# Mixture-of-experts combine: gated rows added into the output by accumulating scatters instead of a table of results

## What was changed

The gates are computed per batch during routing and travel with the packed row in a further column (a row has 130 elements instead of 129); the column that held the row number in "results" holds the token's number. The table "results" and its fills are gone. SyncE stores x (with attention added) to the output during attention. In the expert stage VectorE reads the gates from the packed rows and multiplies ye by them, after the bias; GpSimd's five scatters of an expert go to the output itself with an add as the DMA's operation, and they start only when all scatters of earlier experts have landed. The last stage of loads, products, sums and stores is gone, and the kernel ends when the last scatters have landed.

```diff
--- before.py
+++ after.py
@@ -26,7 +26,7 @@
 HALF = CAP // 2
 SLOTS = E * CAP
 TOKENS = B * T
-ROW = C + 1
+ROW = C + 2
...
     packed = nc.dram_tensor("packed", (SLOTS, ROW), F32, kind="Internal").ap()
 
-    results = nc.dram_tensor("results", (TOPK * TOKENS, C), F32, kind="Internal").ap()
     fill_rows = 8 * P
-    fills = (SLOTS + TOPK * TOKENS) // fill_rows
+    fills = SLOTS // fill_rows
     x_tiles = x_in.rearrange("b (t p) c -> p b t c", p=P)
...
-                sp.wait_ge(s_empty, 2)
+                sp.wait_ge(s_empty, 3)
                 for i in range(SLOTS // fill_rows):
                     sp.dma_start(packed[i * fill_rows:(i + 1) * fill_rows, :].rearrange("(p r) c -> p r c", p=P),
                                  empty[:, :, :]).then_inc(s_fill, 16)
-                for i in range(TOPK * TOKENS // fill_rows):
-                    sp.dma_start(results[i * fill_rows:(i + 1) * fill_rows, :].rearrange("(p r) c -> p r c", p=P),
-                                 empty[:, :, 0:C]).then_inc(s_fill, 16)
...
                 with sp.Fori(0, B - 1) as b:
+                    sp.wait_ge(s_x2, b + 1)
+                    settle(sp, s_mark)
+                    sp.dma_start(out_tiles[:, bass.ds(b, 1), :, :].rearrange("p b t c -> p (b t) c"),
+                                 x[:, bass.ds(b * TPB, TPB), :]).then_inc(s_out, 16)
                     sp.wait_ge(s_scat, b * (16 * TPB * TOPK) + 16 * TPB * TOPK)
                     sp.sem_inc(s_sent, 1)
+                sp.wait_ge(s_x2, B)
+                sp.dma_start(out_tiles[:, B - 1, :, :], x[:, (B - 1) * TPB:B * TPB, :]).then_inc(s_out, 16)
...
+                g.memset(empty[:, :, C:C + 1], NOWHERE).then_inc(s_empty, 1)
+                g.memset(empty[:, :, C + 1:ROW], 0.0).then_inc(s_empty, 1)
+
+                g.memset(odds[:, 0, :], 1.0)
+                g.iota(xn2[:, :, :, C:C + 1], pattern=[[0, TOPK], [P, TPB], [0, 1]], base=-T, channel_multiplier=1,
...
+                        pool.wait_ge(s_gate, b + 1)
...
+                    v.tensor_tensor(out=gap[:, :], in0=best[:, :, 1], in1=best[:, :, 0], op=ALU.subtract).then_inc(s_gap, 1)
...
                     dve.wait_ge(s_rank, b + 1)
+                    dve.wait_ge(s_odds, b * 2 + 2)
+                    v.scalar_tensor_tensor(out=shares[:, 0:TOPK, :], in0=rank[:, :, :], scalar=float(CAP),
+                                           in1=odds[:, :, :], op0=ALU.is_lt, op1=ALU.mult)
                     v.scalar_tensor_tensor(out=slot[:, :, :], in0=choices(), scalar=float(CAP),
                                            in1=rank[:, :, :], op0=ALU.mult, op1=ALU.add)
                     v.tensor_scalar(over[:, :, :], rank[:, :, :], float(CAP), float(2 * SLOTS),
                                     ALU.is_ge, ALU.mult).then_inc(s_slot, 1)
                     dve.wait_ge(s_slot, b + 1)
+                    v.tensor_reduce(out=total[:, :], in_=shares[:, :, :].rearrange("p k t -> p t k"), axis=AX.X,
+                                    op=ALU.add).then_inc(s_total, 1)
                     v.tensor_tensor(out=scatter_at[:, :, :], in0=slot[:, :, :], in1=over[:, :, :], op=ALU.add).then_inc(s_at, 1)
-                    for part, values in ((0, best[:, :, 0:TOPK].rearrange("p t k -> p k t")), (TOPK, rank[:, :, :])):
-                        last = v.tensor_copy(routed[:, part:part + TOPK, b * TPB:(b + 1) * TPB] if isinstance(b, int) else
-                                             routed[:, part:part + TOPK, bass.ds(b * TPB, TPB)], values)
-                    last.then_inc(s_routed, 1)
+                    dve.wait_ge(s_total, b + 1)
+                    v.reciprocal(whole[:, :], total[:, :]).then_inc(s_whole, 1)
+                    dve.wait_ge(s_whole, b + 1)
+                    v.tensor_tensor(out=xn2[:, :, :, C + 1], in0=shares[:, 0:TOPK, :],
+                                    in1=whole[:, None, :].to_broadcast([P, TOPK, TPB]), op=ALU.mult).then_inc(s_gate, 1)
...
+                def expert_odds(b):
+
+                    act.wait_ge(s_gap, b + 1)
+                    a.activation(odds[:, 1, :], gap[:, :], ACT.Exp).then_inc(s_odds, 1)
+                    act.wait_ge(s_odds, b * 2 + 1)
+                    a.activation(shares[:, TOPK, :], odds[:, 1, :], ACT.Copy, bias=1e-9, scale=1e-9).then_inc(s_odds, 1)
...
-                def load_rows(b, par):
-
-                    for k in range(TOPK):
-                        src = results_view[:, k, b] if isinstance(b, int) else \
-                            results_view[:, k, bass.ds(b, 1)].rearrange("p b t c -> p (b t) c")
-                        sp.dma_start(tiles_of(rows[k], b), src).then_inc(s_back[par], 16)
-
-                for par in range(2):
-                    sp.wait_ge(s_store[par], 16 * SJ * (E // 2))
-                for par in range(2):
-                    load_rows(par, par)
-                with sp.Fori(0, B // 2 - 1) as k:
-                    for par in range(2):
-                        sp.wait_ge(s_back[par], k * (16 * TOPK) + 16 * TOPK)
-                        settle(sp, s_mark)
-                        load_rows(k * 2 + (par + 2), par)
-                        sp.wait_ge(s_res, k * 2 + (par + 1))
-                        settle(sp, s_mark)
-                        sp.dma_start(out_tiles[:, bass.ds(k * 2 + par, 1)].rearrange("p b t c -> p (b t) c"),
-                                     tiles_of(rows[0], k * 2 + par)).then_inc(s_out[par], 16)
-                for par in range(2):
-                    sp.wait_ge(s_res, B - 1 + par)
-                    sp.dma_start(out_tiles[:, B - 2 + par], tiles_of(rows[0], B - 2 + par)).then_inc(s_out[par], 16)
-                for par in range(2):
-                    sp.wait_ge(s_out[par], 16 * (B // 2))
...
                 pool.wait_ge(s_at, B)
+                pool.wait_ge(s_gate, B)
                 pool.wait_ge(s_rows, B)
                 settle(pool, s_mark)
                 for i in range(TPB):
                     for k in range(TOPK):
                         scatter_row(nc, packed, xn2, scatter_at, s_scat, i, k)
 
-                def scatter(e, par):
-
-                    pool.wait_ge(s_ye, e * 2 + 3)
+                def add_rows(e, par):
+
+                    pool.wait_ge(s_gated, e + 1)
+                    if not isinstance(e, int) or e > 0:
+                        pool.wait_ge(s_store, e * (16 * SJ))
                     settle(pool, s_mark)
                     for j in range(SJ):
-                        g.indirect_dma_start(out=results, out_offset=bass.IndirectOffsetOnAxis(ap=goal[:, par, j:j + 1], axis=0),
-                                             in_=ye[:, par, j, :], in_offset=None, bounds_check=TOPK * TOKENS - 1,
-                                             oob_is_err=False).then_inc(s_store[par], 16)
-
-                with pool.Fori(0, E // 2) as k:
+                        g.indirect_dma_start(out=out_rows, out_offset=bass.IndirectOffsetOnAxis(ap=goal[:, par, j:j + 1], axis=0),
+                                             in_=ye[:, par, j, :], in_offset=None, bounds_check=TOKENS - 1,
+                                             oob_is_err=False, compute_op=ALU.add).then_inc(s_store, 16)
+
+                pool.wait_ge(s_out, 16 * B)
+                for e in range(2):
+                    add_rows(e, e)
+                with pool.Fori(1, E // 2) as k:
                     for par in range(2):
-                        scatter(k * 2 + par, par)
+                        add_rows(k * 2 + par, par)
+                pool.wait_ge(s_store, 16 * SJ * E)
...
-                    v.tensor_copy(of_expert(goals, e), xe[:, par, :, C:ROW].rearrange("p j a -> p (j a)")).then_inc(s_goals, 1)
+                    v.tensor_copy(of_expert(gates, e), xe[:, par, :, C + 1])
+                    v.tensor_copy(of_expert(goals, e), xe[:, par, :, C]).then_inc(s_goals, 1)
...
-                dve.wait_ge(s_routed, B)
-                v.tensor_tensor(out=gap[:, :], in0=routed[:, 1, :], in1=routed[:, 0, :], op=ALU.subtract).then_inc(s_gap, 1)
...
-                dve.wait_ge(s_egap, 1)
-                then(v.tensor_scalar(denom[:, :], egap[:, :], 1.0, None, ALU.add))
-                then(v.reciprocal(gate[0][:, :], denom[:, :]))
-                then(v.tensor_tensor(out=gate[1][:, :], in0=gate[0][:, :], in1=egap[:, :], op=ALU.mult))
-                for k in range(TOPK):
-                    then(v.tensor_tensor(out=tmp[k][:, :], in0=gate[k][:, :], in1=kept[k][:, :], op=ALU.mult))
-                then(v.tensor_tensor(out=denom[:, :], in0=tmp[0][:, :], in1=tmp[1][:, :], op=ALU.add))
-                then(v.tensor_scalar(denom[:, :], denom[:, :], 1e-9, None, ALU.add))
-                then(v.reciprocal(gap[:, :], denom[:, :]))
-                for k in range(TOPK):
-                    then(v.tensor_tensor(out=gate[k][:, :], in0=tmp[k][:, :], in1=gap[:, :], op=ALU.mult))
-                dve.sem_inc(s_gates, 1)
...
                     if not isinstance(e, int) or e > 1:
```

(90 more changed lines are left out.)

## The program it belongs to

```python
x = x + attn(layernorm(x), wqkv, wo, q_norm_w, k_norm_w)      # 16 heads of 64, causal
x = x + ffn(layernorm(x), router_w, router_b, w1, b1, w2, b2)

# ffn: E = 16, k = 2, d = 128, dff = 512, tokens = 4096, capacity = 640
logits = x2d @ router_w.T + router_b
vals, idx = jax.lax.top_k(logits, k)
gates = jax.nn.softmax(vals, axis=-1)
pos = ...                       # place of this choice in its expert's queue
kept2 = (pos < capacity).reshape(tokens, k)
denom = jnp.sum(gates * kept2, axis=-1, keepdims=True)
gates = jnp.where(kept2, gates / (denom + 1e-09), 0.0)
packed = ...                    # (E, capacity, d), rows set at slot = expert * capacity + pos
h = jax.nn.gelu(jnp.einsum('ecd,edf->ecf', packed, w1) + b1[:, None, :], approximate=False)
expert_out = jnp.einsum('ecf,efd->ecd', h, w2) + b2[:, None, :]
gathered = expert_out.reshape(E * capacity, d)[slot]          # clipped
out = (gathered * w).reshape(tokens, k, d).sum(axis=1)        # w: gates of the kept
```

## The kernel as it stood

| | us |
|---|---|
| median of 3 runs | 1210.46 |
| lowest, highest | 1205.25, 1212.99 |
| profiled execution, its own time | 1214.26 |
| its span | 1212.5 |
| PE busy | 1047.3 (86%) |
| DVE, ACT, POOL busy | 759.4, 756.8, 749.4 (63%, 62%, 62%) |

### One profiled run, no edit

How to read it: one execution, slowest core, us unless ns; L and a number is a source line. 1 busy time by engine, 2 the same in 40 slices (tenths; PEclk the granted TensorE clock), 3 DMA queues, 4 the chain that set the end, 5 groups by cost and what they waited for, 6 DMA issues and landing times. The chain is left out here.

```text
span 1212.5 us, 21809 instructions
## 1 busy us (share of the span) xinstructions
PE 1047.3 (86%) x7232; PEld 749.8 (62%) x7232; DVE 759.4 (63%) x1339; ACT 756.8 (62%) x1866; POOL 749.4 (62%) x550
## 2 busy tenths in 40 slices
PE   2889999999999999999999999999999744999960
PEld 2556676666656666666666667666765434989860
DVE  3686767776776687758766766777677322334424
ACT  4567757876787677768776876777677411334323
POOL 4666666786678667856885776677667211455460
PEclk8699999999999999999999999999999875999995
DMA  4910000000000000000000000000000001333327
GB/s 141 339 55 1 1 2 1 5 10 5 0 5 11 3 0 7 12 0 0 9 10 0 0 11 7 0 2 11 5 1 4 9 3 50 99 113 114 112 62 210
DMA packets 54014, 43.37 MB, mean 36 GB/s; under 512 B 4999, under 2 KB 48302, under 8 KB 53696
## 3 DMA queue, kind: packets, MB, share of 16 engines
q1 hardware_dynamic: 49344, 35.07, 9.6%
q0 software_dynamic: 4608, 7.62, 1.8%
HBM read 23.49 MB, written 21.05 MB: 37 GB/s over the span
## 5 line engine op out<-in xcount | busy, mean ns | idle before, releaser
L696 ACT ACTIVATE prob<-bank_s,negm 128x128 f32<-128x128 f32 (+3 forms) x512 | 265.3, 523 | 60.5 <-DVE negm L578 55.8
L434 POOL TENSOR_TENSOR swp<-sc,sinw 128x512 f32<-128x512 f32 x128 | 223.1, 1763 | 121.4 <-DVE sc L635 121.4
L578 DVE TENSOR_REDUCE negm<-bank_s 128x2 f32<-128x256 f32 (+3 forms) x256 | 209.0, 816 | 96.0 <-PE bank_s L832 96.0
L829 PE MATMUL bank_s<-qkT 64*128 64x128 f32 (+3 forms) x1024 | 210.0, 487 | 0.0
L875 PE MATMUL bank_t<-ident,prob 128*128 128x128 f32 x1280 | 188.9, 279 | 11.0 <-DVE probT L568 6.0
L423 POOL TENSOR_TENSOR rstd<-ssv,half 128x16 f32<-128x16 f32 x64 | 186.6, 2916 | 5.0
L717 ACT ACTIVATE raw<-bank_m 128x384 f32<-128x384 f32 x248 | 121.2, 489 | 102.0 <-PE bank_m L854 92.1
L895 PE MATMUL bank_o<-probT,raw 128*64 128x512 f32 (+3 forms) x1024 | 157.5, 450 | 15.8 <-issue 10.5
L875 PEld LDWEIGHTS bank_t<-ident,prob 128*128 128x128 f32 x1280 | 150.2, 143 | 32.1 <-DVE probT L568 25.5
L407 POOL TENSOR_TENSOR rot<-rot,swp 128x1024 f32<-128x1024 f32 x64 | 155.0, 2421 | 5.0
L1117 POOL DMA_INDIRECT results<-ye,goal x80 | 78.1, 976 | 97.0 <-DVE ye L1192 77.2
(11 more groups left out here) (131 smaller groups left out, 1873.5 us busy)
## 6 DMA issues: line engine op xcount, KB each, us to landing
w<-in_w SPq DMA_DIRECT2D x32, 256.0 KB, 3.0
packed<-empty SPq DMA_DIRECT2D x10, 516.0 KB, 6.1
xe<-packed SPq DMA_DIRECT2D x16, 322.5 KB, 4.1
results<-empty SPq DMA_DIRECT2D x8, 512.0 KB, 6.9
rows<-results SPq DMA_DIRECT2D x16, 256.0 KB, 3.7
x<-in_x SPq DMA_DIRECT2D x8, 256.0 KB, 2.8
out<-rows SPq DMA_DIRECT2D x8, 256.0 KB, 3.5
wqkv<-in_wqkv SPq DMA_DIRECT2D x1, 1536.0 KB, 6.9
```

The source lines that it names most:

```text
L434: last = g.tensor_tensor(out=dst[:, :, :, lo:lo + D // 2], in0=src[:, :, :, hi:hi + D // 2], in1=tab[:, :, None, lo:lo + D // 2].to_broadc ...
L578: v.tensor_reduce(out=negm[:, q, :], in_=bank_s[:, q % 2, :, 0:(q + 1) * P], axis=AX.X, op=ALU.max, negate=True).then_inc(s_negm, 1)
L696: return a.activation(prob_tile(h, q), bank_s[:, q % 2, h, 0:(q + 1) * P], ACT.Exp, bias=negm[:, q, h:h + 1], accum_out=psums[:, par, q, h ...
L829: t.matmul(bank_s[:, q % 2, h, 0:keys], qkT[D * h:D * h + D, par, 0, q * P:keys], qkT[D * h:D * h + D, par, 1, 0:keys], start=True, stop=F ...
```

## Measured

The kernel now needs 1.5% more time.

The kernel became slower: 1225.76 us median (1222.37 to 1229.47) against 1209.07 us median (1205.25 to 1212.99), four runs each, a ratio of 1.0152 with a 95% interval of 1.012 to 1.0184. The profiled execution took 1227.9 us with a span of 1226.2 us, where the one before had 1212.5 us.

The account below looks back on a forecast made before the run. It took experts to keep their 9.35 us pace, leaving a scatter tail: from 1170.6 us two cycles of 8.9 us end near 1188.4 us, plus 2 us routing gives 1190.4 us. Predicted 1190 us, range 1183 to 1218 us.

Parts of the forecast that it names:

- the combine stage, some 29 us after the last landing, would go whole: End of the kernel: the remaining 29 us of the 1212.5 us span, overlapped by nothing, are removed entirely.
- the product with the gates would fit VectorE's idle time: Expert stage, VectorE: the multiplication takes about the bias's 0.88 us and fits into 4.19 us idle for a weight load.
- Routing was charged with 2 us: Routing: a few more operations on eight columns per batch, and wider packed rows, add 2 us.
- the scatters of an expert would stand 1.27 us apart: Expert stage, GpSimd: five issues of 0.97 us with 0.30 us between, the last 5.1 us after the first.
- The sum: Expert stage and tail: a cycle is 5.1 us plus landing plus 0.3 us; two cycles plus routing end at 1190.4 us.
- the landing would grow from 2.4 to about 3.5 us: Expert stage, scatter DMAs: an add reads the output row first, so landing takes near 3.5 us, against 2.4 us plain.
- 3.8 us were assumed: Expert stage, GpSimd: from an expert's last scatter start to the next expert's first, landing of 3.5 us plus 0.3 us.
- a cycle of 8.9 us stays under 9.35 us: Expert stage: one expert's issues, landing and wait take 8.9 us, hidden within the 9.35 us from expert to expert.
- the span ends with the last landing: End of the kernel: two cycles of 8.9 us end near 1188.4 us, plus 2 us of routing, with nothing after.
- the forecast span of 1190.4 us: Whole kernel: scatter tail ending near 1188.4 us plus 2 us of routing, 22 us below the span before.
- The case named for the other side: Expert stage: add lands in 6 us or issues dearer; 11.4 us cycles pace sixteen experts from 1039 us; span 1221 us.
- Slower by over 1%: Whole kernel, timed result: chance 0.24, beside 0.62 for faster by over 1% and 0.14 for within 1%.

## Looking back

### Why the prediction was wrong

The main cause first: an indirect DMA that adds takes GpSimd 1.55 us to issue, where a plain scatter of the same 128 rows of 512 bytes takes 0.97 us. Five of them with the wait until they have landed make a cycle of 11.43 us per expert, above the pace at which TensorE delivers experts in the kernel before, 9.35 us in the pair that was read and 9.54 us on average over 13 steps (1037.90 to 1161.86 us); so GpSimd's chain of scatters paces all sixteen experts, and what that costs (36.9 us at the last scatter) is more than the combine stage that was saved. Versions with the add alone and with the wait alone show it, by the time from the first scatter to the last in one trace of each:

| scatters | first to last scatter, us | median, us |
|---|---|---|
| plain, no wait (the kernel before) | 143.2 | 1206.23 to 1209.07 |
| the changed kernel with plain scatters, with the wait for earlier experts | 146.2 | 1192.04 |
| the changed kernel with every second expert's adds into a spare table, no wait for the expert before | 151.0 | 1193.67 |
| add, into the table of results of the kernel before, no wait | 152.5 | 1219.96 |
| add, with the wait (the change) | 178.9 | 1225.76 |

Each part alone costs 3.0 to 9.3 us here; both together cost 35.7 us. A sum of the two effects would have given 11 to 12 us. What matters is whether GpSimd's cycle passes TensorE's pace: 8.06 us with plain scatters and the wait, 9.25 us at the least for five adds back to back (5 x 1.85, a pause of 0.30 us behind each), 11.43 us for five adds and the wait. With adds of 64 rows, whose issue is 0.145 us shorter, the cycle of the changed kernel fell by 0.72 us, which is five times as much: the issue is in the cycle with its full length.

Step by step:

- That the combine stage, some 29 us after the last landing, would go whole: right. The changed kernel with plain scatters in place of the adds, which has no such stage either, ended with a span of 1188.2 us against 1212.5 us.
- That the product with the gates would fit VectorE's idle time: right. In the version with plain scatters and the wait, where the scatters do not hold the experts up, it took 0.83 us (at 1087.86 us), VectorE idled 2.73 us for a weight load behind it, and the experts followed every 9.61 us on average (1032.11 to 1157.01 us, 13 steps), against 9.54 us before. Routing was charged with 2 us, and the traces do not settle that term: the first scatter of an expert started at 1039.14 us in the changed kernel and at 1037.90 us in the one before, but at 1032.11 us with plain scatters, although nothing that runs ahead of it differs from the change. That is more than the term itself.
- That the scatters of an expert would stand 1.27 us apart, as the plain ones did: this is the step that failed. The sum took 5.1 us from the first to the fifth; in the changed kernel they took 7.4 us (4 x 1.85), and its issue 1.55 us instead of 0.97 us. The issue was carried over from the plain scatter as if the DMA's operation were free for GpSimd, and only the flight was made longer.
- That the landing would grow from 2.4 to about 3.5 us, because the output row has to be read first: 2.7 to 3.4 us in the cycles whose landing the trace shows, counted from the start of the issue. But this includes the longer issue. Two landings near the end of the experts, where the loads are done, compare the two with the same wait, the add first and then the plain scatter (start, duration from the start of the issue):

```profile
1207.08 2.70 DMA out<-ye,goal
1170.21 2.09 DMA out<-ye,goal
```

  Behind the end of the issue the add took 1.15 us to land (2.70 less 1.55) and the plain scatter 1.12 us (2.09 less 0.97). The price of the add is not in the flight. From the last start to the next expert's first, 3.8 us were assumed; 3.5 to 4.2 us were measured in 13 of 15 cycles, 4.4 and 5.0 us in the other two.
- That a cycle of 8.9 us stays under 9.35 us: it would have been so with the issue of a plain scatter; with plain scatters and the wait the chain's own cycle was 8.06 us. With 2.3 us more from the first to the fifth start the sum gives 11.2 us; 11.43 us were measured, and the argument turned over.
- That the span ends with the last landing: wrong as well, by some 5 us. The changed kernel's last add has landed near 1220.7 us (1218.03 + 2.7, an estimate), no byte moves after 1221 us, and the span ends at 1226.2 us. With plain scatters and the wait the last start is at 1178.27 us, its landing near 1180.4 us, and the span ends at 1188.2 us. That this version came so near the forecast span of 1190.4 us is in part luck: its last scatter started 8.6 us earlier than the sum has it (1186.9 us) and landed 1.4 us faster, and the end took 7.8 us that the sum left out.

The case named for the other side (the add lands in 6 us or costs more to issue, a cycle of 11.4 us, a span of 1221 us and 1219 us as timed) had the right cycle, by the second of its two ways. Of the 7 us that it missed, 5 us are the end of the kernel behind the last landing, and the rest is the step from the span to the timed median, which it took as 2 us and which was 0.4 us. Slower by over 1% was given a chance of 0.24: no row of the kernel before showed an add, and the sum took the issue of a plain scatter for that of an add.

The Trainium skill, DMA: Bandwidth & Descriptors, section SWDGE vs HWDGE vs iDMA, says that an accumulating DMA goes only through GpSimd, whose cores compute the descriptors in software and write them to a ring before an engine moves a byte. The traces do not show the descriptors being written, but they show more of them moved and a longer issue: GpSimd's queue moved 4608 packets with plain scatters and 13568 with adds, for the same 80 scatters (112 more for each one), and the issue grew by 0.58 us. The same page of the Trainium skill, section Anatomy of one DMA, has the fixed cost of about 2 us dominated by completion, not by setup; here the measurement decides: 1.55 of the add's 2.70 us are its issue.

The same page of the Trainium skill, section Rules for kernel authors, says of accumulating DMAs that nothing holds the bytes between the read and the write, so that a later one has to wait for the semaphore of an earlier one on the same bytes. That is the reason for the wait in the change; no run here shows a lost sum, since the run without it gave neighbouring experts different tables.

The stretches of busy time agree that TensorE was held up from behind. For the kernel before, 1090 to 1120 us (stretch, length, then busy time and count for PE, PEld, DVE, ACT and POOL, then clock, DMA share, GB/s):

```profile
1090.00:1120.00 30.00, 28.82 (x223) 27.35 (x223) 12.79 (x32) 12.73 (x16) 15.90 (x17) 1.00 0.40 121
```

After:

```profile
1090.00:1120.00 30.00, 24.49 (x177) 23.07 (x176) 13.86 (x35) 9.11 (x11) 20.01 (x14) 0.94 0.47 92
```

In the same 30 us TensorE did 177 matmuls instead of 223, while GpSimd was busy for 20.01 us instead of 15.90 us with fewer instructions, 14 instead of 17. Over the whole stage VectorE's copy of the goals waited 25.0 us for landings, for it may not overwrite a buffer still being read; before, it waited 0.4 us.

### What to carry to other kernels

When a DMA gets another operation, price its issue on the engine that issues it and not only its flight: here 0.58 us for each of five adds took 2.9 of the 3.3 us of slack that GpSimd had per expert, and with the wait for the landing on top it became the engine that sets the pace. When a change also puts those DMAs in a row, add up issues, landing and wait as one cycle and hold it against the pace of the stage; each part alone may be hidden and both together not. A saving of 29 us at the end is no safe margin against 2 us per step over sixteen steps.

### What was not expected of the hardware

- Two kernels that end with GpSimd's own indirect DMAs have a stretch at the end in which nothing is recorded. Windows of the changed kernel's end:

```profile
1220.00:1221.00 1.00, 0.00 (x0) 0.00 (x0) 0.00 (x0) 0.00 (x0) 0.00 (x0) 0.50 0.71 66
1221.00:1222.00 1.00, 0.00 (x0) 0.00 (x0) 0.00 (x0) 0.00 (x0) 0.00 (x0) 0.50 0.00 0
...
1225.00:1226.20 1.20, 0.00 (x0) 0.00 (x0) 0.00 (x0) 0.00 (x0) 0.00 (x0) 0.50 0.00 0
```

  The DMA engines are idle from 1221 us, and the span ends at 1226.2 us. With plain scatters and the wait they were all but idle from 1180 us and the span ended at 1188.2 us. The kernel before, which ends on SyncE's stores, still had a DMA share of 0.66 from 1211 to 1212 us and ended at 1212.5 us. What fills the 5 to 8 us was not tried.

- An add of 128 rows makes 144 packets on GpSimd's queue where a plain scatter makes 32, and one of 64 rows makes 80 (8448 packets in all, less 64 x 32 for the packed rows, over 80), yet the issue of the half-sized add is only 0.145 us shorter for 64 packets fewer. At that rate, an estimate, the 112 packets more of a full add would make up 0.25 of the 0.58 us between a plain scatter and an add; what makes up the rest was not separated.

- The start of the expert stage moves by some 7 us between traces for a reason other than the change: VectorE began the first ye at 1036 us in the traces of the kernel before and of the change, with a mean granted clock of TensorE of 0.72 of full speed from 1010 to 1040 us, and at 1029 us in the changed kernel with plain scatters and in the one with the spare table, with 0.91 and 0.92. From 1010 to 1020 us the clock was 0.50, its lower level of 1.2 GHz, in the first two, and 0.73 and 0.76 in the others. But half of the 7 us was there at the first matmul of the stage (1011.82 us in the change, 1008.15 us with plain scatters), so the clock can account for the other half at most; the cause was not tried. This is why the comparison above goes by the time from the first to the last scatter.
